# Groups of two batches in place of four, with a new split of the tile table, a result ring of eight and a low part in three operations

### What does this kernel compute?

```python
# x (16, 512, 128) f32, adj (512, 512), 8 experts, hidden 341, top 2
def gnn(x):                                  # on the layer-normed x
    x0, h = x, x @ fc_in_w.T + fc_in_b
    w_eff = w * clip(d, 0, 1) @ w.T
    for _ in range(8):
        f = sigmoid(alpha)[:, None] * 0.5 * (adj @ h - h) + h @ w_eff - h + x0
        h = h + f / 8
    return h

def ffn(x):                                  # on the layer-normed x, token by token
    probs = softmax(x @ router_w.T)          # 8192 tokens, 8 experts
    top 2, their probabilities divided by their sum -> gates
    return sum over the two: gate * (silu(x @ w1[e].T) * (x @ w3[e].T)) @ w2[e].T

x = x + gnn(layernorm(x))
x = x + ffn(layernorm(x))
```

### What does the change do?

`GB`, the batches of a group, is 2 in place of 4, so there are 8 groups. The propagation of a group is 256 columns wide in place of 512, two row chunks share a bank, and normalization and routing work on half as many tokens a group, twice as often. The table's parts hold 40, 8 and 23 tiles; the first waits for the first six groups (12 batches; it was 8 batches), the second for the seventh. The last unrolled part of the tile loop begins at tile 56 (it was 48), the four read-backs of the result buffer are issued behind the load of tile 70 (it was 62), and the first sum stands at tile 68 (it was 61). The ring of results holds eight tiles in place of four. In a wide tile the subtraction that gives the low part is three operations of 256 elements in place of one of 768.

```diff
-GB = 4
+GB = 2
+NP = NC // 2
+QT = GB * NC // NP
-FIRST_SUM = 61
+FIRST_SUM = 68
 STARTS = (0, whole_tiles(NG - 2), whole_tiles(NG - 1), NTILES)
-OLD = (2 * TOKENS // NG * (NG - 1) - STARTS[2] * SLOT + E * (SLOT - 1)) // SLOT + STARTS[2]
+OLD = (2 * TOKENS // NG * (NG - 2) - STARTS[1] * SLOT + E * (SLOT - 1)) // SLOT + STARTS[2]
-NY = 4
+NY = 8
 ...
 # SP: what the first tiles' loads wait for
-            for q in range(NC):
-                sp.wait_ge(moved(0, q), MOVED)
-                sp.wait_ge(moved(1, q), MOVED)
+            for g in (NG - 4, NG - 3):
+                for q in range(NP):
+                    sp.wait_ge(moved(g, q), moved_all(g))
             load_tiles(0, STARTS[1])
 ...
 # GpSimd: the last group's scatters between the tiles
-            first_move = 12
+            first_move = 11
             for t in range(NTILES):
-                if t < NC:
-                    ln2_rstd(NG - 1, t)
-                    group_moves(NG - 2, 8 + 2 * t, 10 + 2 * t)
+                if t == 0:
+                    group_moves(NG - 2, 0, 2)
+                elif t < 7:
+                    group_moves(NG - 2, t + 1, t + 2)
+                if 1 <= t <= NP:
+                    ln2_rstd(NG - 1, t - 1)
                 if t == first_move:
                     route(NG - 1)
-                if first_move <= t < first_move + 2 * len(moves16) and (t - first_move) % 3 < 2:
-                    n = (t - first_move) // 3 * 2 + (t - first_move) % 3
-                    if n < len(moves16):
-                        scatters(NG - 1, *moves16[n])
+                if t >= first_move and (t - first_move) % 3 == 0:
+                    n = (t - first_move) // 3
+                    group_moves(NG - 1, n, n + 1)
                 put_tile(t)
 ...
 # VectorE: one group's two batches, with group h = g - 1 behind them
+            def body(g):
+                h, b0, b1 = g - 1, g * GB, g * GB + 1
+                if g > 1:
+                    second_choice(h - 1)
+                v_lo(b0, 0, 0)
+                if g > 1:
+                    gates(h - 1)
+                    place(h - 1)
+                u_all(h)
+                v_lo(b0, 0, 1)
+                next_lo(b1)
+                next_stats(b0 + 2)
+                x2_chunk(h, 0)
+                x2_chunk(h, 1)
+                bias_add(b0)
+                v_lo(b1, 1, 0)
+                next_lo(b1 + 1)
+                ln2_lo(h, 0)
+                v_lo(b1, 1, 1)
+                z_lo(b0, 0, (0, 1))
+                ln2_lo(h, 1)
+                z_lo(b0, 0, (2, 3))
+                bias_add(b1)
+                next_stats(b1 + 2)
+                if g < 3:
+                    weights(g)
+                if g == NG - 1:
+                    table_first()
+                z_lo(b1, 1, (0, 1, 2))
+                first_choice(h)
+                z_lo(b1, 1, (3,))
 ...
 # VectorE: low part of a wide tile
-                    v.tensor_tensor(Hh[:, q, 1], hf[:, q], Hh[:, q, 0], ALU.subtract).then_inc(s("h_parts"), 1)
+                    for c in range(HC):
+                        ins = v.tensor_tensor(Hh[:, q, 1, c], hf[:, q, c], Hh[:, q, 0, c], ALU.subtract)
+                    ins.then_inc(s("h_parts"), 1)
 ...
 # TensorE
+            def body(g):
+                h, b0, b1 = g - 1, g * GB, g * GB + 1
+                xt(b0, 0)
+                vv(b0, 0, (0,))
+                if g > 1:
+                    prefix(h - 1)
+                s2(h, False)
+                vv(b0, 0, (1,))
+                s2(h, True)
+                xt(b1, 1)
+                vv(b1, 1)
+                zz(b0, 0)
+                rt(h, 0)
+                rt(h, 1)
+                if g == NG - 1:
+                    table(0)
+                zz(b1, 1, (0, 1, 2))
+                logits(h)
+                zz(b1, 1, (3,))
 ...
             early(1, 1)
             front(0, 0)
+            prefix(NG - 2)
+            s2(NG - 1, False)
             tiles_loop(pe, early, front, back, between)
```

More of the change, by code:

```diff
@@ L435, in _ @@
             sp.wait_ge(s("table"), 2)
-            for q in range(NC):
-                sp.wait_ge(moved(NG - 2, q), MOVED)
+            for q in range(NP):
+                sp.wait_ge(moved(NG - 2, q), moved_all(NG - 2))
             load_tiles(STARTS[1], STARTS[2])
             sp.wait_ge(s("table"), 3)
-            for q in range(NC):
-                sp.wait_ge(moved(NG - 1, q), MOVED)
+            for q in range(NP):
+                sp.wait_ge(moved(NG - 1, q), moved_all(NG - 1))
             sp.wait_ge(s("pad_st"), 16 + 16 * E)
@@ L518, in scatters @@
                     second_rows(g, q)
[L519 to L523, removed]
+                    pool.wait_ge(s("second_rows"), NP * g + q + 1)
+                scatter(g, k, range(q * QT + half * QT // 2, q * QT + (half + 1) * QT // 2))
@@ L525, in ln2_rstd @@
+            moves = [(q, k, half) for q in range(NP) for k in range(2) for half in range(2)]
             def ln2_rstd(g, q):
-                pool.wait_ge(s("var2"), NC * g + q + 1)
+                pool.wait_ge(s("var2"), NP * g + q + 1)
                 nc.gpsimd.tensor_tensor(rstd2[:, q], var2[:, q], mhalf[:], ALU.pow).then_inc(s("pow2"), 1)
-                pool.wait_ge(s("pow2"), NC * g + q + 1)
+                pool.wait_ge(s("pow2"), NP * g + q + 1)
                 nc.gpsimd.tensor_tensor(shift2[:, q], negm2[:, q], rstd2[:, q], ALU.mult).then_inc(s("rstd2"), 1)
@@ L531, in group_moves @@
             def group_moves(g, first, end):
-                for m in moves16[first:end]:
-                    scatters(g, *m)
+                if g >= 0:
+                    for m in moves[first:end]:
+                        scatters(g, *m)
             ln1_rstd(0, 0)
             ln1_rstd(1, 1)
-            for g in range(NG):
+            ln1_rstd(2, 0)
+            ln1_rstd(3, 1)
+            for g in range(1, NG):
                 if g > 1:
                     route(g - 2)
[L540 to L552, removed]
+                group_moves(g - 2, 0, 2)
+                if 2 * g + 2 < NB:
+                    ln1_rstd(2 * g + 2, 0)
+                group_moves(g - 2, 2, 3)
+                ln2_rstd(g - 1, 0)
+                group_moves(g - 2, 3, 4)
+                ln2_rstd(g - 1, 1)
+                group_moves(g - 2, 4, 7)
+                if 2 * g + 3 < NB:
+                    ln1_rstd(2 * g + 3, 1)
+                group_moves(g - 2, 7, 8)
@@ L629, in z_hi, with u_hi @@
                     copy(Z1[:, c, j, :], z[:, D:2 * D], p2(-SZ)).then_inc(s("z_hi"), 1)
[L631 to L643, removed]
+            def u_hi(g, p):
+                act.wait_ge(s("u_full"), NP * g + p + 1)
+                copy(U[:, 0, 2 * p:2 * p + 2].rearrange("p k n -> p (k n)"), Uf[:, p]).then_inc(s("u_hi"), 1)
@@ new lines, in ln2_norm @@
+            def ln2_norm(g, p):
+                rows = X[:, g * GT:(g + 1) * GT, :].rearrange("p (b k) d -> p k b d", k=NC)
+                act.wait_ge(s("rstd2"), NP * g + p + 1)
+                if g > 0:
+                    act.wait_ge(s("xn2_lo"), NP * (g - 1) + p + 1)
+                for c in range(QT):
+                    ins = nc.scalar.activation(xn2[:, p, c], rows[:, 2 * p + c // GB, c % GB, :], ACT.Identity,
+                                               scale=rstd2[:, p, c:c + 1], bias=shift2[:, p, c:c + 1])
@@ L674, in weights @@
                     ins.then_inc(s("f_hi"), 1)
[L676 to L715, removed]
-                        ln2_hi(g - 1, 0)
-                        ln2_norm(g - 1, 1)
-                        ln2_hi(g - 1, 1)
-                    if tail and j == 2:
-                        rt_evac(g - 1, 0)
-                        rt_evac(g - 1, 1)
-                        ln2_hi(g - 1, 3)
-                    if not tail and j in (1, 2):
-                        weights(j)
-                z_hi(g * GB + 3, 3, range(NC))
@@ L727, in _, with ln1, body0 @@
-            for g in range(NG):
-                body(g, g > 0)
-            u_hi(NG - 1)
+            def ln1(b):
+                if b < NB:
+                    ln1_norm(b, b % 2)
+                    ln1_hi(b, b % 2)
+            def body0():
+                xt_evac(0, 0)
+                ln1_norm(1, 1)
+                v_hi(0, 0, 0)
+                ln1_hi(1, 1)
+                v_hi(0, 0, 1)
+                power_hi(2, 0)
+                power_hi(2, 1)
+                weights(0)
+                power_hi(2, 2)
+                power_hi(2, 3)
+                xt_evac(1, 1)
+                ln1_norm(2, 0)
+                v_hi(1, 1, 0)
+                ln1_hi(2, 0)
+                v_hi(1, 1, 1)
+                z_hi(0, 0, range(NC))
+                z_hi(1, 1, range(NC))
@@ new lines, in body @@
+            def body(g):
+                h, b0, b1 = g - 1, g * GB, g * GB + 1
+                xt_evac(b0, 0)
+                v_hi(b0, 0, 0)
+                ln1(b1)
+                u_hi(h, 0)
+                u_hi(h, 1)
+                v_hi(b0, 0, 1)
```

(207 more changed lines are left out.)

245 lines of the change are left out of this document (59 added, 186 removed).

### What did one profiled run look like?

The page is one execution under the profiler, slowest core; times in us unless marked ns, Lnnn a source line. Parts: engine busy times, 40 slices in busy tenths (PEclk is TensorE's granted clock), DMA queues, the critical chain, the costliest instruction groups (busy, mean ns, idle before and its releaser), DMA issues.

```text
span 675.6 us, 14682 instructions
## 1 busy us (share of the span) xinstructions
PE 568.2 (84%) x4669; PEld 378.2 (56%) x4670; DVE 403.2 (60%) x1187; ACT 347.5 (51%) x763; POOL 330.2 (49%) x365
## 2 busy tenths in 40 slices
PE   3999979999999999999896686798987499998840
PEld 1445435445544554445464475687765388887730
DVE  4965564575757666675675359754543256655774
ACT  2343544458533744367245576666554267775650
POOL 2100010030074755558378753767777766664540
PEclk9898989999999999999998889999989799998975
DMA  7612300000010110101252233345333244579657
GB/s 226 217 54 84 117 26 1 1 0 1 1 48 22 34 34 30 35 13 45 57 98 55 63 63 61 75 98 111 89 78 84 65 93 101 82 213 190 167 184 234
DMA packets 81909, 54.89 MB, mean 81 GB/s; under 512 B 63861, under 2 KB 72565, under 8 KB 80426
## 3 DMA queue, kind: packets, MB, share of 16 engines
q1 hardware_dynamic: 73210, 35.82, 22.0%
q0 software_dynamic: 8640, 18.30, 9.2%
HBM read 22.31 MB, written 24.58 MB: 69 GB/s over the span
## 4 chain that ended last, share of the span: by engine, by line
PE 40%; DVE 19%; POOL 15%; ACT 10%; DMA 7%; issue 6%; SPq 1%; ACTq 0%; DVEq 0%; POOLq 0%
PE ps L1378 10%; PE ps L1380 10%; PE ps L1379 10%; POOL slots L505 8%; POOL ybuf L561 6%; PE ps L1646 3%; PE ps L1648 3%; PE ps L1647 3%; DMA B<-slots 2%; ACT XR L582 2%; ACT B L582 2%; DMA B<-ybuf 2%; ACT xn L592 1%; DVE B L1339 1%; DVE Z L903 1%
## 5 line engine op out<-in xcount | busy, mean ns | idle before, releaser
L561 POOL DMA_INDIRECT ybuf<-xn,B x142 | 144.9, 1020 | 85.4 <-ACT xn L781 55.2
L505 POOL DMA_INDIRECT slots<-pay,idx x128 | 130.8, 1022 | 73.0 <-DVE idx L1085 36.0
L1646 PE MATMUL ps<-B,W 128*128 128x256 f16 x426 | 121.8, 286 | 40.9 <-DVE stage L1321 20.0
L1648 PE MATMUL ps<-B,W 128*128 128x256 f16 x426 | 121.5, 285 | 0.0
L1647 PE MATMUL ps<-B,W 128*128 128x256 f16 x426 | 121.4, 285 | 0.0
L1339 DVE TENSOR_TENSOR B<-stage,B 128x768 f16<-128x768 f32 x55 | 52.8, 959 | 71.8 <-ACT B L582 68.1
L1378 PE MATMUL ps<-W,B 128*128 x426 | 81.6, 225 | 14.0 <-ACT xn L781 14.0
L494 POOL TENSOR_TENSOR rstd<-var,mhalf 128x4 f32<-128x4 f32 x18 | 21.4, 1191 | 139.0 <-DVE var L818 138.9
L1379 PE MATMUL ps<-W,B 128*128 x426 | 80.8, 225 | 0.0
L1380 PE MATMUL ps<-W,B 128*128 x426 | 80.2, 224 | 0.0
L582 ACT ACTIVATE B<-stage 128x768 f16<-128x768 f32 (+2 forms) x104 | 65.4, 656 | 25.3 <-DVE stage L1321 12.4
(11 more groups left out here) (241 smaller groups left out, 1262.2 us busy)
## 6 DMA issues: line engine op xcount, KB each, us to landing
Z<-ybuf SPq DMA_DIRECT2D x4, 1024.0 KB, 6.3
out_rows<-X SPq DMA_DIRECT2D x8, 512.0 KB
stage<-in_w_t SPq DMA_DIRECT2D x2, 1364.0 KB
ybuf<-xn,B POOLq DMA_INDIRECT x142
slots<-pay,idx POOLq DMA_INDIRECT x128, 2.5
U<-ybuf SPq DMA_DIRECT2D x2, 1024.0 KB, 7.2
B<-ybuf SPq DMA_DIRECT2D x2, 1024.0 KB, 12.2
B<-slots SPq DMA_TRANSPOSE x71
```

Source lines behind the costliest of these rows:

```text
L505: nc.gpsimd.indirect_dma_start(out=slots, out_offset=bass.IndirectOffsetOnAxis(ap=places[:, k, tt:tt + 1], axis=0), in_=rows[:, tt, :], in ...
L561: nc.gpsimd.indirect_dma_start(out=ybuf, out_offset=bass.IndirectOffsetOnAxis(ap=XS[:, u, a, 0:1], axis=0), in_=Y[:, u % NY, a, :], in_off ...
L1646: mm(o, hi, XTf[:, u, 0], start=True, stop=False)
L1648: ins = mm(o, lo, XTf[:, u, 0], start=False, stop=True)
```

### How long did it take before?

| what | before |
|---|---|
| median of three runs | 679.2 us |
| the profiled execution's own time | 677.43 us |
| its span | 675.6 us |
| PE busy | 568.2 us (84%) |
| DVE busy | 403.2 us (60%) |
| ACT busy | 347.5 us (51%) |
| POOL busy | 330.2 us (49%) |
| share of the chain that ended last | PE 40%, DVE 19%, POOL 15%, ACT 10%, DMA 7%, issue 6% |
| row scatters (L505) | 128, 1022 ns each |
| result scatters (L561) | 142, 1020 ns each |
| low part of a wide tile (L1339) | 55, 959 ns each |
| granted TensorE clock, whole span | 0.946 |

### What did the forecast say?

TensorE was taken to bound the graph stage and GpSimd's scatters tiles 13 to 40 of the expert stage. The terms summed as 679 - 28 - 8 + 12 = 655 us; the forecast was 654 us, between 634 and 674.

### What happened to the run time?

Change in run time: -4.8%.

| what | before | after |
|---|---|---|
| median | 678.57 us (677.33 to 680.03, 4 runs) | 646.2 us (645.34 to 647.09, 4 runs) |
| ratio | | 0.9522, 95% interval 0.9498 to 0.9547 |
| span of the profiled execution | 675.6 us | 644.3 us |
| result of tile 0 written | 351.6 us | 354.1 us |
| result of tile 12 written | 427.4 us | 408.2 us |

A tile's time is the end of ScalarE's second write into the result ring (L781 before, L782 after), taken from the trace. The kernel is 32 us faster. The rows of this table say where: 2.5 us are lost before tile 0, 21.7 us are gained up to tile 12 (2.3 of them are given back up to tile 21), 18.0 us are gained from tile 21 to 37, nothing from there to 60 (0.6 us are lost), 10.1 us are gained from 60 to 70, and 13.1 us are lost behind the last tile.

The account below looks back on a forecast made before the run.

Parts of the forecast that it names:

- The main mechanism: Last two groups: halving them sends 32 of 64 row scatters out earlier, under a graph stage where GpSimd has room.
- the graph stage: Group boundaries, seven in place of three: 2 us of TensorE idle on each, about 12 us lost in all.
- the end: After the last tiles: tiles take about 7 us less, but more sums follow them; together near zero.
- the low part in three operations: Wide tiles, on VectorE: three operations cost nothing, being off the critical engine.
- GpSimd's time among the tiles: Tiles 13 to 40, GpSimd sets the pace: 16 scatters of 1.26 us leave the path, 20 us gained.
- the wait of the tile loads: Tile loads waiting for the last group's scatters: gained too, raising the scatters' 20 us to about 28 us.
- the start: First 13 tiles: half as much second propagation and normalization among them, perhaps 8 us gained.
- the kind of stall that I feared: Graph stage: in-order VectorE delays evacuation, 7 us TensorE idle per boundary, nearly 50 us lost, about 692 us; slower 0.09.

### Why was the prediction right, and where a term of it was not?

The forecast was 654 us (634 to 674), faster; measured were 646.2 us against 678.57, a ratio of 0.9522 (0.9498 to 0.9547). The main mechanism was right. That the sum came within 8 us is in part luck, as several of its terms were wrong and their errors went both ways: the graph stage and the end by 9.5 and 3 us in opposite directions, and the low part in three operations, put at zero, brings 5 to 7 us inside a term that came out as forecast.

**The main cause, as forecast: GpSimd's time among the tiles.** Halving the last two groups moves 32 indirect row scatters, each about 0.96 us plus 0.30 us of issue, ahead of the last routing. Of the row scatters that GpSimd issues while it also scatters every tile's result there are 28 in place of 50; the others now run under the graph stage. With each row scatter of the last two groups issued once more, to a tensor that nobody reads, the kernel took 671.7 us: 25 of the 32 us are gone. From tile 0 to 38 this costs 24.6 us for 31 more scatters (59 in place of 28). What is lost is time of TensorE, which goes idle: between 500 and 540 us it is busy for 24.35 us before the change, 36.91 after, and 27.23 with the doubled scatters.

**Where in the tiles: the split of the term was wrong, its sum right by luck.** Forecast were 28 us for the stretch where the last group's scatters run, with the wait of the tile loads for them, and 8 for the start. Measured were 18.0 us from tile 21 to 37, nothing for the wait, and 21.7 us up to tile 12; with the 2.3 us given back in between, 37.0 us are gained from tile 0 to 38. In the 18.0 us the scatters are not alone: doubled, they take back 12.3 us from tile 21 to 37, and the low part in one operation costs about 5 us there. The start was mis-sized because I priced only the shorter propagation and normalization there, which is 7 us (tiles 4 to 9: 20.0 us even with doubled scatters against 27.0 before). Before the change, the scatters of the last group but one stood in front of the last group's normalization in GpSimd's order, and each of the tiles 1 to 4 took 9.0 to 9.2 us, now 4.2 to 6.6; with doubled scatters tiles 2 and 3 take 12.2 and 9.1 us again.

**The wait of the loads did not go, it changed its cause.** I counted the wait of the tile loads for the last scatters, about 8 us, as gained. There are 11.5 us between the results of tiles 37 and 38 before, 11.9 after. Before, it was the wait for the last scatters. After, the scatters that tile 40's load waits for are out by 389 us (they are the last group's but one; the last group's are waited for at tile 48), but eight stores of padding rows stand ahead of this load in the SP queue and take 9.65 us to issue. They were there before, ahead of tile 24's load, took 9.64 us, and cost TensorE a wait of 1.7 us. With these stores spread over earlier loads the stall is gone (3.2 us) and the kernel takes 638.0 us, 8 us less.

**The graph stage: 12 us forecast, 2.5 us measured.** I put 2 us of TensorE idle on each group boundary and called seven of them about 12 us (they are 14, and the four that are new are 8). Between 160 and 320 us there is no such idle time: TensorE waits for 1.0 us in all. Four batches take 71.0 us (193.3 to 264.3 us, the ends of their last evacuations), against 73.4 before (109.1 to 182.5), and between 200 and 240 us TensorE is busy for 39.75 of 40 us against 38.91. Up to the result of tile 0 it is idle for 28.2 us, against 29.5 before; the 2.5 us are lost because it is busy for 325.9 us in place of 322.1. The last group is smaller, so 14 batches in place of 12 are fully propagated and routed before the first tile, which may be that work; no run tells. Only the last group, where VectorE builds the first part of the tile table between evacuations, shows the kind of stall that I feared: 42.5 us for two batches in place of 35.5, with 4.3 us of TensorE's wait on the table's rows. That the smaller group is no worse may lie in TensorE having other work between the two propagations; no run tells that apart.

**The end: near zero forecast, 3 us lost.** The tiles 60 to 70 gain 10.1 us, the stretch behind the last tile loses 13.1. I had the gain at 7 us and expected the sums that now follow the tiles (nine) to hide the transfer of 10.26 us that was waited for. They don't: 9.03 us are still waited for, because the last read-backs are queued behind a store that waits for the tenth sum. With this end alone on the kernel before, the time was 680.6 us, a ratio of 1.0023 (0.9985 to 1.0061): the change's end is worth nothing by itself.

**The low part in three operations: "cost nothing" was wrong, it gains.** I put it at zero, as VectorE was off the path. VectorE spends more on it (422 ns three times in place of 959), but with one operation put back the kernel took 653.0 us, a ratio of 0.9591 (0.9557 to 0.9625) where the whole change has 0.9522. I looked at VectorE alone, which is not what a tile waits for. A scatter of GpSimd that starts during the 768-wide subtraction is held until it ends (one that began 0.14 us into it took 1.65 us in place of 0.96), and GpSimd was close to being the limit (30.86 of 40 us busy between 460 and 500 us, without the 0.30 us of issue ahead of each scatter). The delay reaches TensorE through the SP queue, which waits for the scatter of an old tile before it loads a new one: 21.2 us of such waits between 440 and 520 us with one operation, 10.8 with three. The Trainium skill, page "SBUF — State Buffer", section "Who interferes with whom", says that a VectorE instruction with two SBUF inputs contends with a GpSimd instruction that reads SBUF, over a read interface that both share. The subtraction has both inputs in SBUF, and a scatter takes its row numbers from there; if that makes it such an instruction, the subtraction delays it by that rule, and the traces agree (40 of 77 overlapping scatters over 1.1 us with one operation, 15 of 93 with three). The same section tells of a measurement in which this kind of operation did not stall a DMA, and infers that making descriptors needs only the write interface; for these indirect scatters the traces show otherwise, and they decide. Shorter operations hold GpSimd less in total, though they are busy for longer, because a scatter that is already under way is not held (0.98 us at most), and one that begins inside an operation has a shorter one to wait for: the longest took 1.74 us with the operation of 0.96 us, 1.21 us with those of 0.42.

**The ring of eight: no effect.** It had no term in the sum; with a ring of four alone the kernel took 644.6 us, a ratio of 0.9517 (0.9488 to 0.9545), and with doubled scatters and a ring of four 670.3 us against 671.7 with a ring of eight. GpSimd may lag by at most eight tiles in any case, as a tile's load waits for the scatter of the tile eight before it.

So the measured 32 us are, by tile times: 37.0 us from tile 0 to 38, less 2.5 us before tile 0 and 3 us at the end. Of the 37.0 us doubled scatters take back 24.6; 7 us are the last group's shorter chain; and with the low part in one operation 6.7 us are lost. The three were measured one at a time and add up to a little more than the whole.

### What carries over to other kernels?

Where an engine that only issues transfers is at its limit in one stage and has room in the stage before, a smaller last group of work is worth a good part of its issue time: here 24.6 us for 31 scatters of 1.26 us, which are 39 us. Its price is that the serial chain of a group runs more often, and here that gave the busy engine no more idle time (28.2 us up to the first tile's result, against 29.5). A wait at the end of a stretch should be followed one cause further before it is booked as gained: here another queue's issue time stood right behind it (9.65 us), and the gap stayed as long (11.9 us, it was 11.5). And an operation that is off the critical path can still hold up a neighbour that is not; cutting it into shorter ones can pay although it then costs its own engine more.

### What did the runs show of the hardware?

An indirect scatter issued by GpSimd, 0.96 us by itself, took 1.65 us when it started 0.14 us into a 0.96 us subtraction of VectorE with both inputs in SBUF. A scatter already under way when the subtraction began took 0.96 us all the same, and so did one that overlapped an operation of the same length with one input in PSUM. Cutting the subtraction into three made VectorE's time for it 1.27 us in place of 0.96, and the mean result scatter between 440 and 540 us 1.005 us in place of 1.136. Stores from the SP queue to an address held in a register took 9.65 us for eight in a row, with a register load ahead of each, and 0.60 to 0.64 us each for the store alone where they were spread.
